# Three expert weight loads behind half batches 4, 5 and 6 in place of 5, 6 and 7

## The edit

The number of the half batch from which the loads are counted is one smaller, so experts 0 to 2 are loaded behind half batch 4, 3 to 5 behind half batch 5, 6 and 7 behind half batch 6; the second bound keeps half batch 7 from loading. The pads stay where they are, ahead of the loads of their half batch: behind half batch 4 there are now three pads and a load, behind half batch 5 one pad and a load, as before, and behind 6 a load.

```diff
                     i = 2 * b + half - 1
                     for a in pad_starts[3 * i:3 * i + 3] if i >= 0 else []:
                         pad_rows(a, min(PAD_TILES, ROWS // P - a))
-                    e = W_EXPERTS * (2 * b + half - (2 * B - w_loads))
-                    if e >= 0:
+                    e = W_EXPERTS * (2 * b + half - (2 * B - 1 - w_loads))
+                    if 0 <= e < E:
                         load_experts(e, min(W_EXPERTS, E - e))
```

## The computation

```python
def xattn(x, context, mask, W_q, W_k, W_v, W_o, b_o):
    q, k, v = (split into 8 heads of: x @ W_q, context @ W_k, context @ W_v)
    sim = where(mask, q k^T * scale, -max)
    return (softmax(sim) v) @ W_o + b_o

def ffn(x, W1, b1, W2, b2, Wr, br):
    indices = argmax(softmax(x @ Wr + br))
    out = 0
    for i in range(8):                       # every expert adds to every token;
        xi = x * (indices == i)              # the tokens of others go in as zeros
        out = out + relu(xi @ W1[i] + b1[i]) @ W2[i] + b2[i]
    return out

x = x + tanh(g_xattn[0]) * xattn(layernorm(x), ctx, mask, ...)
x = x + tanh(g_ffn[0]) * ffn(layernorm(x), ...)
```

## Where the time went without the edit

| | before |
|---|---|
| median of 3 runs | 153.45 us (153.12 to 154.01) |
| profiled execution | 152.74 us, span 150.6 us |
| TensorE busy | 134.9 us, 90% of the span |
| mean granted clock | 0.981 |
| bytes moved | 18.52 MB, mean 123 GB/s |
| SyncE's queue | 15.94 MB, 37.9% of the DMA engines' span |
| chain that ended last | PE 63%, DVE 10%, DMA 9%, POOL 8% |

### Its profile

The page is one execution under the profiler, slowest core; times in us unless marked ns, Lnnn a source line. Parts: engine busy times, 40 slices in busy tenths (PEclk is TensorE's granted clock), DMA queues, the critical chain, the costliest instruction groups (busy, mean ns, idle before and its releaser), DMA issues.

```text
span 150.6 us, 3501 instructions
## 1 busy us (share of the span) xinstructions
PE 134.9 (90%) x1188; PEld 110.7 (73%) x1188; DVE 91.3 (61%) x239; ACT 75.0 (50%) x185; POOL 69.4 (46%) x93
## 2 busy tenths in 40 slices
PE   5989868989998999999999999997977999999940
PEld 5958657758765977688766687575876999999930
DVE  0596985786559777869975398685950443344310
ACT  1545626667675456685348834601005666666700
POOL 6763003668789413222346433627500266555560
PEclk9999999999999999999999999999779999999997
DMA  4850000693954928939949580021234444000000
GB/s 128 247 139 0 5 1 0 211 287 116 320 135 156 306 66 271 258 99 233 263 47 351 108 273 0 0 72 39 87 88 115 135 129 132 27 25 30 19 0 0
DMA packets 20853, 18.52 MB, mean 123 GB/s; under 512 B 2916, under 2 KB 19089, under 8 KB 20837
## 3 DMA queue, kind: packets, MB, share of 16 engines
q1 hardware_dynamic: 18340, 15.94, 37.9%
q0 software_dynamic: 864, 1.58, 3.1%
q10 hardware_dynamic: 1632, 0.79, 1.9%
HBM read 8.10 MB, written 10.59 MB: 124 GB/s over the span
## 4 chain that ended last, share of the span: by engine, by line
PE 63%; DVE 10%; DMA 9%; POOL 8%; issue 5%; ACT 2%; SPq 0%; ACTq 0%; POOLq 0%
PE bank_pv L1099 7%; PE banks_s L1081 6%; PE banks_s L1251 5%; PE bank_misc L1267 4%; PE bank_pv L1251 4%; PE bank_q L1267 4%; PE bank_misc L1112 4%; PE banks_s L1074 4%; PE bank_pv L1103 3%; DMA wq_sb<-in_L_xattn_W_q_dram 3%; PE banks_s L1039 3%; DVE maxima L722 2%; PE banks_s L1043 2%; PE bank_misc L995 2%; DMA routed<-rows,slot 2%
## 5 line engine op out<-in xcount | busy, mean ns | idle before, releaser
L452 POOL TENSOR_TENSOR p_sum<-probs 128x512 f32<-128x512 f32 x16 | 20.7, 1293 | 39.1 <-ACT probs L577 33.2
L722 DVE TENSOR_REDUCE maxima<-banks_s 128x4 f32<-128x1024 f32 x16 | 19.6, 1222 | 11.3 <-PE banks_s L1043 11.2
L577 ACT ACTIVATE probs<-banks_s,mask_bias 128x512 f32<-128x512 f32 x32 | 21.3, 684 | 10.1 <-PE banks_s L1081 10.0
L1099 PE MATMUL bank_pv<-probs,v_sb 128*64 128x256 f32 x128 | 17.3, 392 | 0.0
L508 POOL DMA_INDIRECT out_dram<-a_place,probs x7 | 8.1, 1161 | 15.6 <-DVE a_place L950 15.6
L946 DVE COPY w_tile<-w_sb 128x516 f32 x15 | 6.4, 430 | 13.6 <-ACT a_place L635 12.2
L626 ACT ACTIVATE xsT<-banks_s 128x128 f32<-128x128 f32 x15 | 4.1, 277 | 18.6 <-PE banks_s L1241 18.6
L1099 PEld LDWEIGHTS bank_pv<-probs,v_sb 128*64 128x64 f32 x128 | 7.8, 136 | 4.5 <-ACT probs L577 0.4
L547 ACT ACTIVATE qk_hi<-bank_q 128x512 fp32r<-128x512 f32 x13 | 7.8, 598 | 5.3 <-PE bank_q L997 5.2
L716 DVE TENSOR_TENSOR qk_lo<-bank_q,qk_hi 128x512 fp32r<-128x512 f32 x13 | 8.9, 687 | 2.4 <-ACT qk_hi L547 2.1
L1103 PE MATMUL bank_pv<-p_sum,ones_v 128*64 128x256 f32 x64 | 9.7, 381 | 0.7 <-POOL p_sum L452 0.7
(11 more groups left out here) (230 smaller groups left out, 338.0 us busy)
## 6 DMA issues: line engine op xcount, KB each, us to landing
routed<-pad SPq DMA_DIRECT2D x13, 642.5 KB, 6.5
w_sb<-in_L_ffn_W_dram SPq DMA_DIRECT2D x4, 768.0 KB, 7.0
rows<-routed SPq DMA_DIRECT2D x8, 128.5 KB, 2.1
w_sb<-in_L_ffn_W_dram SPq DMA_DIRECT2D x2, 512.0 KB, 5.2
probs<-routed SPq DMA_DIRECT2D x6, 128.5 KB, 2.2
x_sb<-in_x_dram SPq DMA_DIRECT2D x2, 256.0 KB, 5.2
ctx_sb<-in_ctx_dram ACTq DMA_DIRECT2D x2, 192.0 KB, 5.1
wq_sb<-in_L_xattn_W_q_dram ACTq DMA_DIRECT2D x1, 256.0 KB, 4.7
```

What stands on the lines that cost most here:

```text
L452: pool.tensor_tensor(p_sum[:, n % 2, :], probs[:, n % 2, 0, :], probs[:, n % 2, 1, :], ALU.add)\
L577: act.activation(probs[:, n % 2, jb, :].rearrange("p (k n) -> p k n", k=2), banks_s2[:, :, jb * S:(jb + 1) * S], ACT.Exp, bias=mask_bias[: ...
L722: dve.tensor_reduce(maxima[:, b, 2 * hp:2 * hp + 2, :].rearrange("p h n -> p (h n)"), banks_max(m)[:, :, :].rearrange("p k (n j) -> p (k n ...
L1099: pe.matmul(dst[DH * k:DH * (k + 1), 0:S], v_sb[:, b % 2, jb, h * DH:(h + 1) * DH], probs[:, n % 2, jb, k * S:(k + 1) * S], start=(jb == 0 ...
```

## Measured

New time over old: 1.0354, so slower.

| | before | changed |
|---|---|---|
| median, 10 runs each | 153.17 us (152.4 to 154.01) | 159.05 us (157.5 to 160.49) |
| ratio | | 1.0354, 95% interval 1.0312 to 1.0397: slower |
| profiled execution, span | 150.6 us | 157.2 us |
| mean granted clock | 0.981 | 0.975 |

Runs over 1.5% above the fastest of their kernel are left out of every ratio; here these are two of the changed kernel, 160.39 and 160.49 us.

A forecast was written before the change was run, and what follows sets the result against it. TensorE was taken to set the pace, so a wait in its order is paid in full. About 1.1 us of wait less 0.25 us at half batch 7 gave +0.85 us: 154.3 us, range 153.1 to 155.8.

The forecast's parts named there:

- The wait, predicted at 0.6 to 2.1 us: TensorE at 68.63 us, half batch 5's score products: load through at 68.5 to 70.0, rows land 0.7 us later.
- The queue's order: SyncE's queue: if it keeps order, half batch 5's rows, issued at 64.33 us, move only after 1.57 MB of weights.
- Half batch 6's rows still arrive: Behind half batch 5's shorter load, begun some 1 to 2 us later, these rows should still arrive.
- Half batch 7's wait of 0.47 us: Its rows no longer follow a 1.57 MB load; at most 0.47 us returned, perhaps half; 0.25 us in the sum.
- The other side: Half batch 5: rows pass the load, or load through by 67.5 us; with 0.47 us saved, 153.0 us.

## Review

### Why the prediction was wrong

It put the harm in the right place and missed its size: 154.3 us, at most 155.8, against 159.05 us. Two steps failed: the wait for the rows was put at 0.6 to 2.1 us and was 3.28, and the work behind the wait was taken to run as before, but ran at half clock, which cost 2.47 us more. A third, smaller one is the wait of half batch 7, which came back as 1.23 us of others.

**The main cause.** The weights of experts 0 to 2 (1.57 MB), issued behind three pads (1.97 MB), stand ahead of half batch 5's two rows of negated maxima. The rows landed at 72.26 us; in the kernel before they were in when TensorE wanted them at 68.63. TensorE, whose program goes on with just these products, waited 3.28 us, and the work behind the pause ran at the 1.2 GHz level (granted clock 0.50) for some 5.5 us, which cost 2.47 us more. With only this load moved and the other two left where they were, the wait was 3.23 us and the kernel took 160.46 us (one run). With half of this load ahead of the rows the wait was 0.60 us, the clock stayed at full, and the ratio to the kernel before was 1.006 (1.000 to 1.012) in place of 1.035 (1.031 to 1.040). That ratio rests on five of ten runs; the other five took 156.4 to 157.3 us, and no trace shows why, so the wait is shown to go with the load more firmly than the whole of the time.

**The wait, predicted at 0.6 to 2.1 us: mis-sized, 3.28.** The prediction let the load end at 70.0 us at the latest, by the 263 to 351 GB/s of some other stretches, and the rows land 0.7 us on. The DMA records of the changed kernel put the last packet of load and rows, which look alike there, at 71.03 us, and the rows were complete at 72.26: 1.0 us more than the upper bound in the load, 0.5 us more in the landing. The 0.7 us came from no row; from the last such packet to the landing it was 0.8 us with the rows on ScalarE's queue and 1.2 us here. The load was slow at its start: only 184 and 231 GB/s moved in the two stretches from 62 to 66 us, where the pads go over into the weights. The first packets of the weights moved at 64.19 us while the last packets of the pads moved at 66.22 (64.54 before). In the run with half of the load ahead of the rows that half was through at 68.57 us, 3.9 us behind the end of the pads in the kernel before, while the second half took 2.5 us more. The kernel before shows the same at its own change from a pad to the weights, 193 GB/s from 68 to 70 us, in a slice of 233 GB/s that the prediction's 263 to 351 left out. Why the pace falls there stays open. The sum also took 1.1 us out of its range of 0.6 to 2.1, below the middle.

**The queue's order: right in effect, too narrow as a reason.** The prediction let the rows wait because they share SyncE's queue. Issued on ScalarE's queue they still came late, with a wait of 2.63 us and 159.4 us; on GpSimd's with 2.55 us and 159.75 us. On ScalarE's, the rows' packets, issued by 66.57 us, moved from 69.33 us on. The order of issue held, as far as these runs show, across the queues. The Trainium skill's page "DMA: Bandwidth & Descriptors" says in the section "Issuing engines are not separate DMA queues" that transfers of all issuing engines run on the same 16 DMA engines; these two runs agree. The same page's section "Queues, rings and completion order" has each engine take turns between queues packet by packet, by which rows on a queue of their own would have been let in soon; in these runs they were not, and for this case the measurement decides. Whether the order is made in the engines, or the rows' packets came to them late, stays open.

**The clock: left out.** The prediction priced the wait alone. Behind 3.28 us of pause the granted clock was 0.50, and one step took 8.44 us in place of 5.97. With TensorE kept at work through the whole wait by 20 added products, the clock stayed at full there and the step took 5.95 us, so with the pause gone the low clock was gone too. How much of the measured 5.9 us is the clock's is known from the profile alone. The added products took 4.72 us, so about 1.0 us was to be won by them, and the kernel with them was not faster (158.4 to 160.8 us); in its profile the clock fell later, behind two shorter waits that the changed kernel passed at full clock. With 14 added products a pause of 0.73 us was left and the granted clock still fell to 0.50 (in one long execution, 163.1 us); how long a pause it takes is not shown.

**Half batch 6's rows still arrive: right, with some luck.** There is no wait for them in the changed kernel. The load ahead of them was issued 1.8 us later than before, as foreseen, and ended 3.1 us later (78.27 against 75.21 us); but TensorE was late by then, and the rows were issued 6.1 us later (81.14 against 75.00). With half of the first load moved, where TensorE was only some 1.2 us late, there was no wait for them either.

**Half batch 7's wait of 0.47 us, to be returned by half: wrong.** The whole wait went, and two new ones of 0.60 and 0.63 us for VectorE came, 0.76 us more than was saved. VectorE's product `r_u` took 1.27 us in place of 0.43 beside GpSimd's sum `p_sum`, which it now met. With only the first load moved, a wait for rows stayed there (0.81 us), `r_u` took 0.43 us and the waits for VectorE were absent; in the profiles of all five other edits the wait for rows was gone, `r_u` took 1.26 to 1.28 us, and both waits for VectorE were there. So at most 0.84 of the 1.23 us come from `r_u`; the rest, at least 0.39 us by this estimate, is near to the 0.47 us by which TensorE, without its old wait, came sooner. The Trainium skill's page "SBUF — State Buffer", section "SBUF: two separate sides", says that a VectorE operation with two inputs in SBUF and a GpSimd operation that reads SBUF shut each other out for the whole of the one that began first; `r_u` began 0.28 us into `p_sum` and ended 0.28 us behind it, which agrees.

**The other side** (rows that pass the load, 153.0 us) was not seen on any of three queues.

### What to carry to other kernels

A small transfer that the busiest engine waits for paid here for the bytes issued ahead of it, and another queue did not help; what has slack is better issued behind it, or in pieces that are through before it is needed. Count the backlog to its last packet and the landing behind that, with the slowest pace that the trace shows for such transfers, and look at what a pause of TensorE does to the granted clock of the work behind it (here 2.47 us on one step). A wait that is taken away on the busiest engine can bring two other engines together, as `r_u` and `p_sum` here: look at what they do at that moment before the gain is booked.

### What was not expected of the hardware

- Rows issued on a queue of their own, ScalarE's or GpSimd's, moved only about 4 us later, with the backlog of SyncE's queue (69.33 us for an issue at 64.66; 71.44 for one at 67.13).
- Issuing itself took longer when transfers had backed up: SyncE's two row issues took 1.33 us before and 2.83 us behind the load.
- VectorE's 128x256 product `r_u` took 1.27 us beside GpSimd's 128x512 sum, 0.42 us alone.
- The change from pads to weights was slow in both kernels: 193 GB/s from 68 to 70 us before, 184 and 231 GB/s from 62 to 66 us in the changed kernel.
